# A routed mixture of experts after a linear attention on one core: expert chunks worked in rows, loads that wait on counted sequences, split weights kept

## What was changed

- The slots of an expert are read in five chunks of 256 consecutive slots (`places_v` by expert and chunk), not strewn over the partitions. Chunk 0 of an expert then holds its first 256 tokens.
- The 40 chunks are worked in rows: chunk 0 of all eight experts, then chunk 1 of all, and so on (`c % E` is the expert, `c // E` the row). All engines' expert code is written out; so are steps 4 to 7 on ACT and DVE.
- `seen` keeps one entry per sequence. At the start of step 9 PE sums the entries of seven sequences (`count`), and DVE finds for each chunk how many sequences must have been sent until its 256 slots are full (`find_needs`, `needs`, at most 8).
- POOL counts the sequences whose sends have landed (`landed`), in the middle of the next sequence's sends. SP loads a chunk when `landed` has reached the chunk's number, which SP reads from SBUF (`value_load`), and when its buffer (one per expert) is free.
- PE no longer waits for the last sends, and the 20 warm-up transposes are gone.
- First weight: PE centres it in steps 8 and 9, one expert at a time through two banks (`centre_w1`); ACT and DVE split it straight from there (`w1_hi`, `w1_lo`). Second weight: ACT and DVE split one expert's per step from step 2 on (`w2_hi`, `w2_lo`). All sixteen pairs of parts are kept in SBUF, over which later the eight `pair` buffers lie.
- `yo` and `row_tokens` have 16 slots of one chunk; DVE takes the token numbers and weights out of the rows themselves in `weigh_out`.

```diff
-    places_v = places.rearrange("(e p t) c -> e p (t c)", e=E, p=P)
+    blank_v = places.rearrange("(e p t) c -> e p (t c)", e=E, p=P)
+    places_v = places.rearrange("(e m p t) c -> e m p (t c)", e=E, m=NCH, p=P)
...
@@ SP
-            for u in range(2):
-                sp.wait_ge(sent[u], NB // 2 * TILES * TOP * ON_QUEUE)
-            for u in range(2):
-                load_rows(Seq.fixed(u))
...
+            for e in range(2, E):
+                load_w2(e)
+
+            sp.wait_ge(needs_set, 1)
+            for c in range(CHUNKS):
+                m, e = divmod(c, E)
+                wait(sp, yo_ready, c - E + 1)
+                sp.wait_ge(landed, sp.value_load(needs[0:1, m, e:e + 1], min_val=1, max_val=NB))
+                sp.dma_start(rows[:, e].rearrange("p t c -> p (t c)"), places_v[e, m]).then_inc(rows_in[e], ON_QUEUE)
...
             for b in range(NB):
-                wait(sp, out_ready, b - PAIRS + 1)
-                sp.dma_start(pair[:, b % PAIRS].rearrange("p t k d -> p (t k d)"), shares_v[b]).then_inc(pair_in[b], ON_QUEUE)
+                sp.dma_start(pair[:, b].rearrange("p t k d -> p (t k d)"), shares_v[b]).then_inc(pair_in[b], ON_QUEUE)
@@ POOL
+            def arrived(b):
+
+                pool.wait_ge(sent[b], TILES * TOP * ON_QUEUE)
+                pool.sem_inc(landed, 1)
+
...
+                        if t == TILES // 2 and k == 0 and b.n > 0:
+                            arrived(b.n - 1)
@@ PE
+            def centre_w1(e):
+
+                if e == 0:
+                    pe.wait_ge(w1_in, E * ON_QUEUE)
+                    pe.wait_ge(centre_set, 1)
+                    pe.wait_ge(phik_ready, NB * CH)
+                elif e == 1:
+                    pe.wait_ge(phiq_ready, NB * CH)
+                wait(pe, w1_lo_ready, e - 1)
+                mm(w1_bank(e)[:], centre[:], w1[:, e, :], start=True, stop=True).then_inc(w1_centred, 1)
...
-            pe.wait_ge(spots_ready, NB)
-            pe.wait_ge(centre_set, 1)
-            pe.wait_ge(w1_in, E * ON_QUEUE)
-            for e in range(E):
-                mm(bank[e][:], centre[:], w1[:, e, :], start=True, stop=True).then_inc(w1_centred, 1)
-
-            for u in range(2):
-                pe.wait_ge(sent[u], NB // 2 * TILES * TOP * ON_QUEUE)
-            for k in range(WARM_UP):
...
@@ ACT
+            def w1_hi(e):
+
+                act.wait_ge(w1_centred, e + 1)
+                nc.scalar.copy(w1_hl[0][:, e], w1_bank(e)[:]).then_inc(w1_hi_ready, 1)
...
-            run(act, step, 3, NB + 1, (4, 8))
...
+            run(act, step, 3, NB + 1, (NB + 2, NB + 2))
@@ DVE
+            def w1_lo(e):
+
+                dve.wait_ge(w1_hi_ready, e + 1)
+                low(w1_hl[1][:, e], w1_bank(e)[:], w1_hl[0][:, e]).then_inc(w1_lo_ready, 1)
```

More of the change, by code:

```diff
@@ L36 @@
 ON_QUEUE = 16
-WARM_UP = 20
 HEAD_WARM = (14, 8)
@@ L197, in moe_layer @@
[L197 to L208, removed]
+        row_tokens = sb("row_tokens", [P, KEPT, PAIR], I32)
@@ new lines, in moe_layer @@
+        with nc.sbuf_tensor("pair", [P, NB, TILES, TOP, D], F32) as pair:
+            pass
+        w1_hl = [sb(f"w1_{h}", [P, E, I], F32R) for h in ("hi", "lo")]
+        w2_hl = [sb(f"w2_{h}", [P, E, IB, D], F32R) for h in ("hi", "lo")]
+        with nc.sbuf_tensor("x1t", [P, CH, 512], F32) as x1t:
+            pass
+        rt_hl = [sb(f"rt_{h}", [P, 2, PAIR * P], F32R) for h in ("hi", "lo")]
+        with nc.sbuf_tensor("w_raw", [P, 4, P], F32) as w_raw:
+            pass
+        with nc.sbuf_tensor("short", [P, NCH, E, NB - 1], F32) as short, \
+                nc.sbuf_tensor("late", [P, NCH, E], F32) as late:
+            pass
@@ new lines, in moe_layer @@
+        yt = sb("yt", [P, 2, PAIR * P])
+        with nc.sbuf_tensor("w1", [P, E, I], F32) as w1:
+            pass
+        hid_hl = [sb(f"hid_{h}", [P, 2, IB, PAIR * P], F32R) for h in ("hi", "lo")]
+        with nc.sbuf_tensor("empty", [P, ET, PAY], F32) as empty, \
+                nc.sbuf_tensor("zeros", [P, TILES * TOP * D], F32) as zeros, \
+                nc.sbuf_tensor("wr_raw", [E, P], F32) as wr_raw, \
+                nc.sbuf_tensor("wr_raw_t", [P, E], F32) as wr_raw_t, \
+                nc.sbuf_tensor("ones_f", [P, P], F32) as ones_f, \
+                nc.sbuf_tensor("centre", [P, P], F32) as centre:
+            pass
@@ L211, in moe_layer @@
+        yo = sb("yo", [P, KEPT, PAIR, D])
+        xn = sb("xn", [P, 2, TILES, D + 1])
+        xt = sb("xt", [P, CH, 512])
+        kx = sb("kx", [P, CH, 512])
+        qx = sb("qx", [P, CH, 512])
+        phik = sb("phik", [P, CH, 512])
+        phiqt = sb("phiqt", [P, 2, CH, 512])
+        on = sb("on", [P, CH, 512])
+        ot = sb("ot", [P, CH, 512])
         w_in, wr_in = sem("w_in"), sem("wr_in")
@@ L290, in run, with walk, w1_bank @@
                 step(doer(Seq.fixed(t), t, t), t)
[L292 to L299, removed]
-                for u in range(2):
[L301 to L337, removed]
+        def walk(rows, hidden, late, last):
+            rows(0)
+            for c in range(CHUNKS):
+                if c + 1 < CHUNKS:
+                    rows(c + 1)
+                hidden(c)
+                if c >= 2:
+                    last(c - 2)
+                if c >= 1:
+                    late(c - 1)
+            last(CHUNKS - 2)
+            late(CHUNKS - 1)
+            last(CHUNKS - 1)
+        def w1_bank(e):
+            return b_q if e % 2 else b_k
         block = ctx.enter_context(nc.Block())
@@ L359, in _, with load_w2 @@
             for e in range(E):
[L360 to L373, removed]
+                sp.dma_start(blank_v[e], empty[:].rearrange("p t c -> p (t c)")).then_inc(empty_stored, ON_QUEUE)
+            def load_w2(e):
+                wait(sp, w2_lo_ready, e - 1)
+                sp.dma_start(w2[:, e % 2], w2_v[e]).then_inc(w2_in[e % 2], ON_QUEUE)
             for e in range(E):
                 sp.dma_start(w1[:, e], w_inter[e]).then_inc(w1_in, ON_QUEUE)
-            for u in range(2):
-                load_weights(Seq.fixed(u))
+            load_w2(0)
+            load_w2(1)
             sp.wait_ge(zeros_set, 1)
@@ L705, in turn_y @@
                 ins.then_inc(y_turned, 1)
-            run_experts(pe, lambda before, e, after: walk(
-                before, e, after, lambda e: None, turn_rows, hidden, expert_out, turn_y))
+            walk(turn_rows, hidden, expert_out, turn_y)
         @block.scalar
@@ L1133, in step, with split_rows, relu @@
                     first_stats(2 * t, 2 * t + 1)
+                if t <= NB:
+                    w2_lo(t - 2)
+                if t == NB:
+                    w1_lo(5)
             dve.wait_ge(ones_set, 1)
             head()
[L1137 to L1152 removed]
+            run(dve, step, 2, NB + 1, (NB + 2, NB + 2))
+            def split_rows(c):
+                w = c % 2
                 dve.wait_ge(rt_hi_ready, c + 1)
                 low(rt_hl[1][:, w, :], bank[w][:, 0:PAIR * P], rt_hl[0][:, w, :]).then_inc(rt_lo_ready, 1)
[L1156 to L1158 removed]
+            def relu(c):
+                w = c % 2
                 for h in range(2):
```

267 lines of the change are left out of this document (146 added, 121 removed).

## What the kernel has to compute

```python
x = x + attention(layernorm(x), w_qkv, w_out)          # elu(q)+1, elu(k)+1, kv = k^T v, out = q kv / norm
logits = layernorm(x) @ W_router.T + b_router          # T = 8192 tokens, 8 experts
top_vals, top_idx = top_k(softmax(logits), 2)
# per expert: the first `capacity` (1280) tokens that chose it, in order of the token number
hmid = relu(einsum('ceh,ehi->cei', inputs_tokens, experts_inter))    # 128 -> 512
out  = einsum('cei,eih->ceh', hmid, experts_out) * weights           # 512 -> 128
x = x + zeros.at[used_tokens].add(out)
```

## The kernel as it stood

| | |
|---|---|
| median of 3 runs | 536.74 us (536.04 to 537.78) |
| the profiled execution | 540.11 us, its span 538.4 us |
| mean granted clock of PE over the span | 0.778 of full speed |
| busy: PE, PE weight loads, DVE, ACT, POOL | 338.5, 295.0, 272.1, 163.3, 208.3 us |
| HBM read, written | 22.95 MB, 33.16 MB |
| indirect DMAs of POOL | 128 sends, 80 shares |

### Profiler output for the unedited kernel

One profiled execution on the slowest core, in us unless ns is written; L12 is line 12 of the kernel. 1 busy time (PEld: TensorE's weight loads), 2 busy tenths in 40 slices (PEclk: granted clock), 3 DMA queues, 4 the chain that ended last, 5 costly groups with the idle time before them and its releaser, 6 DMA issues. The chain is left out here.

```text
span 538.4 us, 7473 instructions
## 1 busy us (share of the span) xinstructions
PE 338.5 (63%) x2233; PEld 295.0 (55%) x2233; DVE 272.1 (51%) x1009; ACT 163.3 (30%) x365; POOL 208.3 (39%) x227
## 2 busy tenths in 40 slices
PE   4686777829529529349157151699999999885000
PEld 4474556618418418247146120699899889785000
DVE  8448237617505506418235231268676757653291
ACT  3623225204114114124011011255545555432000
POOL 2001720560640640732714727136555555445100
PEclk9978757955955957858756567799999999999555
DMA  7899800010110000100000000433133312111699
GB/s 194 285 414 419 340 28 1 34 55 1 34 35 1 33 33 0 36 16 5 25 7 6 12 3 8 132 91 106 35 113 108 108 39 90 31 39 36 242 394 315
DMA packets 35170, 52.55 MB, mean 98 GB/s; under 512 B 4807, under 2 KB 27431, under 8 KB 33089
## 3 DMA queue, kind: packets, MB, share of 16 engines
q1 hardware_dynamic: 28480, 41.43, 21.7%
q0 software_dynamic: 6656, 10.72, 6.2%
HBM read 22.95 MB, written 33.16 MB: 104 GB/s over the span
## 5 line engine op out<-in xcount | busy, mean ns | idle before, releaser
L441 POOL DMA_INDIRECT places<-xs,spot x128 | 125.1, 978 | 210.5 <-issue 210.5
L457 POOL DMA_INDIRECT shares<-yo,row_tokens x80 | 79.9, 999 | 81.4 <-issue 60.5
L1162 DVE SCALAR_TENSOR_TENSOR hid_lo<-bank,hid_hi 128x512 fp32r<-128x512 f32 x80 | 53.0, 687 | 22.5 <-issue 12.9
L859 ACT ACTIVATE hid_hi<-bank 128x512 fp32r<-128x512 f32 x80 | 46.3, 605 | 26.9 <-PE bank L668 14.2
L668 PE MATMUL bank<-rt_hi,w_hi 128*128 128x256 f32 x160 | 48.5, 303 | 3.2 <-DVE rt_lo L1144 2.5
L668 PE MATMUL bank<-hid_hi,w_hi 128*128 128x256 f32 x160 | 48.3, 302 | 1.5 <-DVE yo L1181 1.5
L668 PE MATMUL bank<-rt_lo,w_hi 128*128 128x256 f32 x160 | 45.2, 283 | 0.0
L668 PE MATMUL bank<-rt_hi,w_lo 128*128 128x256 f32 x160 | 45.2, 282 | 0.0
L668 PE MATMUL bank<-hid_hi,w_lo 128*128 128x256 f32 x160 | 45.1, 282 | 0.0
L668 PE MATMUL bank<-hid_lo,w_hi 128*128 128x256 f32 x160 | 45.1, 282 | 0.0
L514 PE MATMUL bank<-ident,g_sb 128*128 128x128 f32 x8 | 3.3, 418 | 63.5 <-issue 36.8
(11 more groups left out here) (143 smaller groups left out, 754.3 us busy)
## 6 DMA issues: line engine op xcount, KB each, us to landing
shares<-zeros SPq DMA_DIRECT2D x8, 1024.0 KB
pair<-shares SPq DMA_DIRECT2D x8, 1024.0 KB, 11.6
places<-empty SPq DMA_DIRECT2D x8, 720.0 KB, 9.3
rows<-places SPq DMA_DIRECT2D x8, 576.0 KB
xs<-in_L_attn_x_dram SPq DMA_DIRECT2D x8, 512.0 KB, 4.9
out_dram<-xs SPq DMA_DIRECT2D x8, 512.0 KB, 6.1
w<-L_ffn_experts_inter_dram SPq DMA_DIRECT2D x8, 256.0 KB, 8.8
w<-n_L_ffn_experts_out_dram SPq DMA_DIRECT2D x8, 256.0 KB
```

The lines of the kernel that those rows point to most:

```text
L441: g.indirect_dma_start(out=places, out_offset=bass.IndirectOffsetOnAxis(ap=spot[:, b.n, k, t:t + 1], axis=0), in_=xs[:, b.n, t, :], in_off ...
L457: g.indirect_dma_start(out=shares, out_offset=bass.IndirectOffsetOnAxis(ap=row_tokens[:, e.u, t:t + 1], axis=0), in_=yo[:, e.u, t, :], in_ ...
L859: f(hid_hl[0][:, v, 2 * h:2 * h + 2, :].rearrange("p i n -> p (i n)"), bank[2 + 2 * v + h][:], ACT.Relu).then_inc(h_hi_ready, 1)
L1162: v.scalar_tensor_tensor(out=lo, in0=bank[2 + 2 * w + h][:], scalar=0.0, in1=hi.bitcast(F32), op0=ALU.max, op1=ALU.subtract).then_inc(h_lo ...
```

## A guess before measuring

PE and POOL take turns in the attention, then PE bounds the experts, after 29 us of only centring; DMA nearly fills the end. Terms sum to -10.4 on 538.4, giving 528.0; less 1.7 for the profiled run, 526.3 us, range 511 to 542.

## Timing with the edit

Run time went down by 4.4%.

The changed kernel takes 512.92 us (511.5 to 514.4, four runs), the kernel before 536.39 us on the same chip: ratio 0.956, 95% interval 0.953 to 0.960, or 23.5 us less. The forecast was 10.4 us less. The profiled executions differ by more, 538.4 against 510.8 us of span, because that of before was one of its longer ones. Some executions of a kernel are slower than the rest; a ratio in this text compares the faster ones alone, a time is the median of all. A step in the middle of the attention took 37.5 us in both profiled executions, but for one of 40.2 before; on other chips and in other executions steps of 33.3 to 37.9 us were seen, so times of different chips are compared only through the kernel before that ran beside them.

The account below looks back on a forecast made before the run.

Parts of the forecast that it names:

- Waiting and warm-up gone: Start of the experts: PE turns the first rows at 314.3 us, not 344.7, with no load holding this up: -30.4 us.
- Centring moved: Steps before the last `spot`: first-weight centring, formerly hidden under the sends, now delays the attention: +14 us, bounds 5 to 19-plus.
- my own low end: Centring in the attention: 5 us, if four us and more lies where sequence 7's results were late anyway.
- Loops written out: Attention steps on ACT and DVE: nothing gained, as a looped and a written-out step both took 37.5 us.
- No switch of experts: Experts: weight splits leave the space between chunks, seven switches gone: -6 us, bounds 2.5 and 12.
- the 17.5 lost us: Expert stretch of the kernel before: 40 chunks cost PE 133 us of 150.5, the remaining 17.5 being lost.
- Sends beside chunks, shares in a queue, cold start: Start of the experts: first chunks beside sends +7 us, shares queued behind sends +2, first chunk at the lower clock +2.
- The queue of shares: Behind the last sends: four to five chunks' shares wait, POOL runs unbroken for some 20 chunks; +2 us, bounds 0 to 10.
- Rival A: Expert start beside sends: overlap is free, late results hang on PE's attention work, not POOL; 512.3 us, chance 0.20.
- Rival B: Last sends and share backlog: POOL issuing 60 us without pause makes PE's results late; 548.3 us, chance 0.15.

Follow-up runs that it names:

- the waiting variant: Changed kernel with PE held until all sends have landed before the first chunk: 509.08 us, ratio 0.959; on another chip 509.93 us, 0.957.

## Looking back

### Why the prediction was wrong

The forecast had less than half of the gain. Its sign and its first term were right, and two terms were mis-sized the same way: the centring, which it made too dear, and the switch of experts, for which it gave too little back.

- *Waiting and warm-up gone, -30.4.* Right: the first row follows the counts of sequence 7, with no wait for a load. The overlap itself, with all it costs, is worth 9 to 10 us against the waiting variant.
- *Centring moved, +14.* The term that was too large by 8: the last step grew by 5.7 us. The variant with the centring behind the steps shows that it costs no more in the steps than there; what it costs in itself no run shows. I had priced links of ACT, DVE and PE one behind the other, and passed over my own low end, that they fall into time in which the logits were late anyway.
- *Loops written out, 0.* Perhaps mis-sized: 6 to 9 us in the kernel before, of which the traces of the result show 2.8, in the one step. I compared two steps of one trace, a looped and an unlooped one, which were alike, and wrote that no step was longer than the others; the looped step from 135.33 to 175.57 was, with 40.2 us. The rule that the Trainium skill gives under Runtime: NRT & Kernel Launch, Instruction fetch mechanics, points the right way here, though no run shows that fetched code is the reason, and the step in which DVE's loop jumps back, from 175.57 to 213.07, took 37.5 us like the rest.
- *No switch of experts, -6.* The other term that failed: 13.5 us, from 150.4 to 136.9, beyond its bound of 12, and 10 to 11 against the variants of the kernel before with loops written out. I counted PE's open waits and left the late results of the 17.5 lost us to POOL in general. They come with rows of four shares, and those rows stand behind the switches.
- *Sends beside chunks, shares in a queue, cold start, +11.* Near: 151.4 against 136.7, so 14.7. The queue of shares that I feared didn't form, since PE finished hardly a chunk beside the sends.
- *The sum.* -30.4 + 5.7 - 13.5 + 14.7 = -23.5 is the measured difference, but that it fits so closely is luck. In the two traces the steps up to the last `spot` but one give 2.9 us more and the end 1 more, which makes up the 27.6 us between the spans, and the profiled execution of before was itself 3.7 us above its median.
- *Rival A* gave 512.3 us, and 512.92 came out. That is luck: its reason, free overlap, is false. The overlap lost 14.7 us, and two other terms made up for it. By the rule of the Trainium skill under SBUF — State Buffer, SBUF: two separate sides, that a DMA can't be slowed by compute nor the reverse, A would have been right. The runs don't test the rule, for none shows where the two get in each other's way; they show that one can't conclude from it that an overlap is free, since PE's results reach others late beside rows of indirect DMAs.
- *Rival B* had the mechanism and the wrong place. Its price was being paid already, in every step of the attention.

### What to carry to other kernels

When engines take turns in a profile although no wait in the code joins them, slow the one that looks busy before building an overlap: here a pause of under 1 us behind every second indirect DMA gave 61 us to the old kernel, against 23.5 us of a large rewrite. Work between two steps of a pipeline costs more than the wait it shows, if it makes another engine work in bursts. And the parts of a sum that were argued from one trace need a second one of the same kernel, when a step's length jumps by a tenth between executions.

### What was not expected of the hardware

- Beside unbroken rows of indirect DMAs from POOL the results of PE reach ACT and DVE late: up to 16 us in a row of 16, ACT waiting for them up to 3.8 us at a time, once 6.0, with rows of 4, hardly at all (2.5 us in four steps, where it was 69) with pairs and 0.65 us more between. PE's own rows give early starts for them. Why is open: no run changed what a DMA moves, or the engine that issues it.
- A pause of one small memset and its wait costs POOL 0.65 us behind a pair, of which the memset is 0.17 (3.21 us per pair in place of 2.56).
- The same kernel's attention steps, with the same work, took 37.4 to 38.0 us on one chip and 33.3 to 36.8 on another, and 33.8 to 37.7 within one trace of the waiting variant.
